# Thirteen feature tables and one matmul a column for a convolution's matrices; a fourth product buffer; one ring for x, y and d

## What was changed

- The three products of a column (low by high, high by high, high by low) are put side by side in the rows of one matmul, as each column needs at most 42 features: 13 tables of up to 126 rows hold the features so. A column takes one matmul; 16 of the 192 columns (those of two of the fourteen row offsets) take two: 208 matmuls a chunk.
- The tables are built once a chunk: a matrix `pick` (112 x 1664 float32, by DMA into m_top before it is filled) gathers the features in 13 float32 matmuls, ScalarE copies them with a mask to a float32r part, VectorE subtracts. All must be done before the first piece.
- The basis has 48 blocks a chunk instead of 54, with 32 to 128 rows each (4,224 rows instead of 5,792, of 2,048 bytes), the small ones first. The first four come during stage_mix. The d loads of the first five channels stand between the basis blocks 8 to 40.
- G_RING (product buffers) goes from 3 to 4. The rings of xs (stage_spectra), y (stage_mix, was 6), d (stage_conv, 5) and xr (stage_out, was 6) share one buffer of 5 slots; the last channels' slots are filled with x for stage_out while stage_conv still runs. stage_mix no longer waits for its last stores at its end.

```diff
+SLOTS, B_RING, SPAN = 5, 4, 1024
...
-def stage_mix(nc, keep, scratch):
+def stage_mix(nc, io, keep, scratch):
...
-    X_RING, Y_RING = 4, 6
+    X_RING, Y_RING = 4, SLOTS
...
-            for k in range(Y_RING):
-                sp.wait_ge(stored[k], all_stored(k, STEPS * CT // Y_RING))
+                if n == STEPS * CT // 2:
+
+                    for k in range(B_RING):
+                        block = keep["shared"][:, k * PIECE * 128:(k + 1) * PIECE * 128].rearrange("p (c f) -> p c f", f=128)
+                        sp.dma_start(block[0:32], io["basis"][k][0:32]).then_inc(keep["basis_in"][k], 16)
...
 def stage_conv(nc, io, keep, scratch):
...
-    G_RING = 3
+    G_RING = 4
...
+            def load_pick(t):
+
+                wait(sp, top_done, t)
+                sp.dma_start(pick, io["pick"]).then_inc(pick_in, 16)
...
                 wait(sp, basis_cast, n - B_RING + 1)
-                sp.dma_start(basis[0:rows(n), n % B_RING], io["basis"][n % BLOCKS][0:rows(n)]).then_inc(basis_in[n % B_RING], 16)
-            for n in range(B_RING):
+                rows = order[n % PIECES][2]
+                sp.dma_start(basis[0:rows, n % B_RING], io["basis"][n % PIECES][0:rows]).then_inc(basis_in[n % B_RING], 16)
+            load_pick(0)
+            sp.dma_start(masks[:], io["masks"]).then_inc(masks_in, 16)
+            def load_span(n):
+
+                wait(sp, low_set, HID - D_RING + (n - HID) % D_RING + 1)
+                wait(sp, small_in, HID - D_RING + (n - HID) % D_RING + 1)
+                sp.dma_start(d[0:DIM, n].rearrange("p s n -> p (s n)")[:, 0:SPAN], io["x_tiles"][:, n * SPAN:(n + 1) * SPAN]).then_inc(keep["x_in"][n], 16)
...
+            for n in range(B_RING, PIECES):
                 load_basis(n)
-            for t in range(D_RING):
-                load(t)
-            for n in range(B_RING, BLOCKS):
-                load_basis(n)
+                if n == B_RING:
+                    for k in range(SLOTS):
+                        sp.wait_ge(keep["y_stored"][k], stores[k])
+                if n % 8 == 0 and n // 8 <= D_RING:
+                    load(n // 8 - 1)
             for t in range(HID):
                 if t % CHUNK and t + D_RING < HID:
                     load(t + D_RING)
+                if t + D_RING >= HID:
+                    load_span(t % D_RING)
...
+            def build(chunk, b):
+
+                pe.wait_ge(pick_in, 16 * (chunk + 1))
+                wait(pe, built, chunk * len(BUILDS) + b - MAKE_RING + 1)
+                first, last, _ = BUILDS[b]
+                for k in range(first, last):
+                    ins = pe.matmul(view(ps[:], b % MAKE_RING * 1024 + (k - first) * 256, [[1, 2 * CHUNK]]), pick[0:KFEAT, k],
+                                    keep["base"][0:KFEAT, chunk * 2 * CHUNK:(chunk + 1) * 2 * CHUNK], start=True, stop=True, skip_group_check=True)
+                ins.then_inc(built_ps, 1)
+
             def make(n):
 
                 wait(pe, made[n % 2], (n - MAKE_RING) // 2 + 1)
-                chunk, k = divmod(n, PIECES)
-                groups = (0, 1) if k >= SINGLE else (1,) if NROW <= k * PIECE < NROW + NSIDE else (0,)
-                block = chunk * BLOCKS + k + max(0, k - SINGLE)
-                for h in groups:
-                    pe.wait_ge(basis_cast, block + 1)
-                    for c in range(PIECE):
-                        for part in range(2):
-
-                            first, last = h == groups[0] and part == 0 and c % 2 == 0, h == groups[-1] and part == 1
-                            ins = pe.matmul(view(ps[:], n % MAKE_RING * 1024 + c * 256, [[1, 2 * CHUNK]]), cast[:, block % C_RING, c],
-                                            keep["feat"][part][:, h, chunk * CHUNK:(chunk + 1) * CHUNK].rearrange("p t s -> p (t s)"),
-                                            start=first, stop=last, skip_group_check=True)
-                    block += 1
+                pe.wait_ge(built, (n // PIECES + 1) * len(BUILDS))
+                pe.wait_ge(basis_cast, n + 1)
+                for c, used in enumerate(order[n % PIECES][1]):
+                    for k in used:
+                        ins = pe.matmul(view(ps[:], n % MAKE_RING * 1024 + c * 256, [[1, 2 * CHUNK]]), cast[:, n % C_RING, c], table(k),
+                                        start=(k == used[0]), stop=(k == used[-1]), skip_group_check=True)
                 ins.then_inc(made_ps, 1)
...
@@ -736,8 +792,10 @@
 
                 wait(sp, summed, n - RING + 1)
                 sp.dma_start(g[:, k, :, 0:size], dram(scratch["g"], at, [[GROW, DIM], [DIM * GROW, 2], [1, size]])).then_inc(g_in[k], 16)
-                wait(sp, out_st[k], 16 * (n // RING))
-                sp.dma_start(xr[:, k, 0:size], io["x_tiles"][:, at:at + size]).then_inc(x_in[k], 16)
+                if n >= SLOTS:
+                    slot = n % SLOTS
+                    wait(sp, out_st[slot], 16 * (n // SLOTS))
+                    sp.dma_start(xr[slot][:, 0:size], io["x_tiles"][:, at:at + size]).then_inc(x_in[slot], 16)
```

More of the change, by code:

```diff
@@ L50, with piece_order @@
 EPS = 1e-5
+SLOTS, B_RING, SPAN = 5, 4, 1024
+def piece_order():
+    order = []
+    for k, table in ((2, 2), (3, 3), (1, 4), (0, 11)):
+        order += [(NROW + k * P8 + h, ((table,),) * PIECE, 32) for h in (0, PIECE)]
+    for e, rows in enumerate((32, 48, 64, 96, 112, 128)):
+        for n, table in ((13 - e, 0), (e, 1)):
+            order += [((13 - n) * P8 + h, ((table,),) * PIECE, rows) for h in (0, PIECE)]
+    for n in (6, 7):
+        order += [((13 - n) * P8 + h, ((11, 12),) * PIECE, 128) for h in (0, PIECE)]
+    for p, (mid, left, right) in enumerate(((2, 3, 4), (5, 7, 9), (6, 8, 10))):
+        order += [(NROW + NSIDE + p * P8 + h, ((mid,),) * PIECE, 128) for h in (0, PIECE)]
+        order.append((NROW + NSIDE + 24 + p * P8, ((mid,), (mid,), (mid,), (left,)), 128))
+        order.append((NROW + NSIDE + 24 + p * P8 + PIECE, ((left,), (right,), (right,), (mid,)), 128))
+    return order
 def wait(eng, sem, value):
@@ L85, in stage_spectra @@
         xhat, w_parts = keep["xhat"], keep["w_parts"]
-        xs = sb("xs", [DIM, X_RING, STEP])
+        xs = [keep["ring"][0:DIM, k].rearrange("p s n -> p (s n)")[:, 0:STEP] for k in range(SLOTS)]
+        xs += [keep["shared"][0:DIM, k * STEP:(k + 1) * STEP] for k in range(X_RING - SLOTS)]
         xp = sb("xp", [128, P_RING, GP, DIM])
@@ L243, in _ @@
                     pe.wait_ge(products, 2)
[L245 to L248, removed]
+                    pe.matmul(ps[:, FEAT, 0:HID], sel3[:], q3[:, 0], start=True, stop=True)
+                    for k in range(3):
+                        pe.matmul(ps[:, FEAT, HID:2 * HID], sel5[:, k], q5[:, 0, k], start=(k == 0), stop=(k == 2))
                     for ct, (bank, at) in enumerate(FILT_AT):
@@ L328, in all_stored @@
         def all_stored(slot, times):
-            return 16 * times * len(runs[slot % CT])
+            return 16 * sum(len(runs[(slot + k * Y_RING) % CT]) for k in range(times))
         @block.sync
@@ L404, in stage_conv @@
         OUT, TOP = (0, O_RING), 6
-        d = sb("d", [128, D_RING, 2, NPATCH])
+        d = keep["ring"]
         y_high = sb("y_high", [128, H_RING, 2, OWN], F32R)
@@ L426, in stage_conv @@
         d_in = [sem(f"d_in{k}") for k in range(D_RING)]
-        basis_in = [sem(f"basis_in{k}") for k in range(B_RING)]
+        basis_in = keep["basis_in"]
         made_ps, made = sem("made_ps"), [sem("made_dve"), sem("made_act")]
@@ L439, in stage_conv, with table, build_ps, build_high @@
         block = ctx.enter_context(nc.Block())
[L442 to L452, removed]
         def keep_piece(eng, copy, n):
-            k = n % PIECES
+            col = order[n % PIECES][0]
             eng.wait_ge(made_ps, n + 1)
             for store, first, size in ((m_row, 0, NROW), (m_side, NROW, NSIDE), (m_top, NROW + NSIDE, NTOP)):
-                if first <= k * PIECE < first + size:
-                    own_at = k * PIECE - first
+                if first <= col < first + size:
+                    own_at = col - first
                     out = store[:, :, own_at:own_at + PIECE]
             copy(out, view(ps[:], n % MAKE_RING * 1024, [[1, 2 * CHUNK], [256, PIECE]])).then_inc(made[n % 2], 1)
+        def table(k):
+            return tab[:, k] if k < 8 else tab_more[:, k - 8]
+        def build_ps(b):
+            return view(ps[:], b % MAKE_RING * 1024, [[256, BUILDS[b][1] - BUILDS[b][0]], [1, 2 * CHUNK]])
+        def build_high(b):
+            first, last, _ = BUILDS[b]
+            return spare[:, TABLES * 128 + first * 2 * CHUNK:TABLES * 128 + last * 2 * CHUNK].bitcast(F32R).rearrange("p (n c) -> p n c", c=2 * CHUNK)
         def own_patches(t):
@@ L524, in _ @@
                 if t % CHUNK == 0:
-                    for k in range(BLOCKS if t else 0):
-                        load_basis(t // CHUNK * BLOCKS + k)
+                    if t:
+                        load_pick(t)
```

(76 more changed lines are left out.)

97 lines of the change are left out of this document (52 added, 45 removed).

## The program it belongs to

```python
x = groupnorm(x)                                   # 4 x 96 x 256 x 256, 32 groups
x = einsum('oc,bchw->bohw', w_in, x)               # 96 -> 384 channels
xf = rfft2(8x8 patches of x) * fft_filt            # a filter per channel and frequency
x = irfft2(xf)
x12 = dwconv3x3(x, w_dw)                           # depthwise, 384 channels
x1, x2 = x12[:, :192], x12[:, 192:]
x = gelu(relu(dwconv3x3(x1, w_dw3))) * relu(dwconv5x5(x2, w_dw5))
out = x_in + einsum('oc,bchw->bohw', w_out, x)     # 192 -> 96 channels
```

## Where the time went without the edit

| what | value |
|---|---|
| time, median of 3 runs | 1140.12 us (1137.36 to 1141.33) |
| the profiled execution's own time | 1134.94 us |
| its span on the slowest core | 1133.4 us |
| busy: PE, DVE, ACT, POOL | 971.3, 651.4, 598.2, 432.0 us |
| matmuls that make matrices (L547) | 864, 432 a chunk |
| y_d<-y, a store of 544 KB in stage_mix, from issue to landing | 5.5 us |
| xr<-in_x_tiles and g<-g_d in stage_out, from issue to landing | 16.6 and 19.9 us |
| HBM read and written | 196.58 and 93.00 MB |

### One profiled run, no edit

One profiled execution on the slowest core, in us unless ns is written; L12 is line 12 of the kernel. 1 busy time (PEld: TensorE's weight loads), 2 busy tenths in 40 slices (PEclk: granted clock), 3 DMA queues, 4 the chain that ended last, 5 costly groups with the idle time before them and its releaser, 6 DMA issues. The chain is left out here.

```text
span 1133.4 us, 25900 instructions; the slowest of 8 cores (1118.8 to 1133.4 us)
## 1 busy us (share of the span) xinstructions
PE 971.3 (86%) x7464; PEld 865.6 (76%) x7464; DVE 651.4 (57%) x864; ACT 598.2 (53%) x912; POOL 432.0 (38%) x891
## 2 busy tenths in 40 slices
PE   4586599999389899999999697999999995887787
PEld 4586599898279899999999697999999995222222
DVE  3376677666134677787777244787777773222222
ACT  3265466565233566666666233666666663433333
POOL 0000000000345667776776455677667672000000
PEclk9699699999689899999999798999999998989889
DMA  9996399999975799999999774999999995999997
GB/s 233 266 266 170 95 348 343 330 334 341 242 202 182 185 255 266 278 265 262 275 269 265 199 219 134 254 265 271 262 263 264 263 271 156 301 318 314 303 300 249
DMA packets 128727, 291.30 MB, mean 257 GB/s; under 512 B 24324, under 2 KB 49503, under 8 KB 128576
## 3 DMA queue, kind: packets, MB, share of 16 engines
q1 hardware_dynamic: 121424, 264.68, 82.5%
q10 hardware_dynamic: 7168, 24.97, 7.4%
HBM read 196.58 MB, written 93.00 MB: 255 GB/s over the span
## 5 line engine op out<-in xcount | busy, mean ns | idle before, releaser
L561 PE MATMUL psC<-y_high,mat_high 128*128 128x256 f32 x1152 | 338.7, 294 | 17.4 <-POOL d_top L708 12.3
L561 PE MATMUL psC<-y_low,mat_high 128*128 128x256 f32 x1152 | 322.4, 280 | 0.0
L561 PE MATMUL psC<-y_high,mat_low 128*128 128x256 f32 x1152 | 322.1, 280 | 0.0
L645 DVE TENSOR_TENSOR y_low<-d,y_high 128x1024 fp32r<-128x1024 f32 x192 | 236.7, 1234 | 77.4 <-ACT y_high L605 65.6
L561 PEld LDWEIGHTS psC<-y_high,mat_high 128*128 128x128 f32 x1152 | 219.1, 190 | 20.8 <-issue 19.9
L561 PEld LDWEIGHTS psC<-y_high,mat_low 128*128 128x128 f32 x1152 | 220.1, 191 | 0.0
L561 PEld LDWEIGHTS psC<-y_low,mat_high 128*128 128x128 f32 x1152 | 218.4, 190 | 0.0
L605 ACT CAST y_high<-d 128x1024 fp32r<-128x1024 f32 x192 | 200.4, 1044 | 2.0 <-DMA d<-y_d 0.8
L766 PE MATMUL psD<-g,w_out 96*96 96x512 f32 x268 | 136.6, 663 | 43.4 <-ACT g L747 41.6
L619 ACT ACTIVATE shared<-psC 128x272 f32<-128x272 f32 x192 | 76.4, 398 | 175.4 <-DMA g_d<-shared 133.0
L766 PEld LDWEIGHTS psD<-g,w_out 96*96 96x96 f32 x268 | 45.7, 179 | 133.5 <-issue 133.4
(11 more groups left out here) (91 smaller groups left out, 1635.3 us busy)
## 6 DMA issues: line engine op xcount, KB each, us to landing
d<-y_d SPq DMA_DIRECT2D x384, 271.8 KB, 5.2
y_d<-y SPq DMA_DIRECT2D x64, 544.0 KB, 5.5
g<-g_d SPq DMA_DIRECT2D x33, 768.0 KB, 19.9
g_d<-shared SPq DMA_DIRECT2D x192, 104.0 KB
y_d<-y SPq DMA_DIRECT2D x64, 272.0 KB, 5.1
xp<-in_x_patches SPq DMA_DIRECT2D x17, 768.0 KB, 14.3
xr<-in_x_tiles SPq DMA_DIRECT2D x33, 384.0 KB, 16.6
out<-xr ACTq DMA_DIRECT2D x33, 384.0 KB, 7.6
```

What stands on the lines that cost most here:

```text
L561: pe.matmul(out[:, j * NT:(j + NJ - 1) * NT], mat[mk][:, t // 2 % 2, start:start + 128], parts[yk][:, q % 2 * (NJ - 1) * NT:(q % 2 + 1) * ...
L645: v.tensor_tensor(split(y_low, t % L_RING), own_patches(t), split(y_high, t % H_RING).bitcast(F32), ALU.subtract).then_inc(low_set, 1)
```

## A guess before measuring

With TensorE's work halved, the load path was to pace the making of matrices; stage_out was DMA-bound. Savings of 12 (second chunk), 21 (first) and 4 (stage_out), less 1 (stage_mix), gave 36 us: 1104 us, likeliest 1102, range 1087 to 1119.

## Measured

Change in run time: -1.6%.

The changed kernel takes 1118.53 us (median of four runs, 1117.29 to 1122.57) against 1138.74 us for the kernel before in the same measurement: a ratio of 0.9835, 95% interval 0.9814 to 0.9856, or 18.8 us less (16.4 to 21.2); the two medians lie 20.2 us apart. The sum of the prediction was 36 us, its likeliest time 1102 us. The ratios here are those of the fast runs (in some executions the cores of one die are granted a lower clock and the kernel is slower), the medians of whole kernels in the experiments are over all runs, and for the run with the tables built once, whose profiled execution had one such die, the stage times are those of the other die's four cores.

What follows compares the result with a forecast made beforehand.

Steps and rivals of the forecast that it cites:

- Second making: Making of the matrices for the second chunk: the load path sets the pace, 42 us for 48 blocks against 57 us.
- Second chunk as a whole: From the last tile through the second round of making matrices: saving about 12 us.
- The gap: From the last tile to the next making of matrices: about 13 us against 7 us, for pick load and table builds.
- the ten blocks that get ready: Before the second round of making matrices: ten basis blocks get ready during pick load and table builds, within about 12 us saved.
- First chunk: First round of making matrices: a wait behind d loads closes partly and the drain of stores is hidden, saving about 21 us.
- not waiting for the last stores: Between stage_mix and the first making of matrices: the drain of the stores is hidden, part of about 21 us saved.
- the hole of 11 us: First round of making matrices: the 11.14 us wait behind five d loads closes partly, part of about 21 us saved.
- The product buffer: Tiles of stage_conv: a fourth product buffer brings nothing, as TensorE is full there.
- The last stage: stage_out, bound by DMA: moving 2 MB of x earlier is 6 us, of which 4 counted, as its ring is shorter.
- The mixing: stage_mix: loses about 1 us with five slots.
- The clock: Making of matrices: TensorE, half idle, granted 1.2 GHz, takes most of the gain, 1146 us; all slower outcomes together 0.04.

## Looking back

### Why the prediction was right in its direction and wrong in its size

The sum of the terms was 36 us less, and 1102 us was called likeliest, 38 us below the time known then; measured were 1118.53 us, some 19 us less. The direction held, and the time lies at the very end of the stated range (1087 to 1119 us), but the size was half. That it is not further off is partly luck: the costs missed in the first chunk and a gain put at nothing, that of the product buffer, went against each other.

**What the time came from.** The main cause of the gain is that the makings of the matrices got 27 us shorter in their two rounds (65.9 to 52.5 and 57.4 to 43.9 us), and they did so because 11 fewer basis blocks were left to load and cast once the matmuls of a making began, 42 for 53: 48 blocks are used instead of 54, and six instead of one are cast by then. The pace of a block hardly changed (second making: 1.07 us before, 1.02 after; 11 blocks at 1.07 us are 11.8 us of its 13.5). That TensorE had half of the matmuls was the small part. With every matmul issued twice (416, where the kernel before had 432) the makings took 56.4 and 46.5 us, still 20.4 us less than before in the two, so with the new blocks in place the halving was worth 3.9 and 2.6 us. The five blocks that are cast earlier were dearly bought: while the tables are built the gaps ahead of the two makings grew by 4.3 and 8.1 us, which is what leaves about 15 us of the 27; the tiles gave another 5.3. No run kept the old blocks with the new matmuls, or the reverse with the old sizes; how the 20.4 us split between fewer, shorter and earlier blocks is counted from the traces and not shown by a run.

That the loads hold the making is shown by runs. At most 4 blocks are under way at a time, and a slot goes round in the landing (3.5 us for 256 KB) and a cast (0.61 us), about 1.0 us a block. With 3 blocks under way instead of 4 the two makings took 17.2 us more (61.2 and 52.4 us) and the whole was back at the time of the kernel before (ratio 1.0008). With all blocks cut to 32 rows they took 21.4 us less (42.5 and 32.5 us) and the whole 1099.56 us. With half or all of the matmuls doubled the second making stayed at 45.5 and 46.5 us. The Trainium skill, SBUF — State Buffer, section "The DMA setup-cost knee", says that each transfer pays a roughly fixed 2 us whatever its bytes, with a fit of 2 us plus the bytes at 436 GB/s. By that fit, as an estimate, 256 KB would land in 2.6 us and 64 KB in 2.2. The trace has 3.5 us, with three others under way, and 1.8 us: a quarter of the bytes takes half of the time, so that a large part is fixed agrees, but the sizes do not, and the measurement decides.

**Second making, nearly right.** That the loads would set the pace once TensorE had half of the work was right. 42 us were estimated for 48 blocks paced by them; 43.9 us were measured, though six of the blocks were already cast and four landed, which the sum had counted as a further gain.

**Second chunk as a whole, off by half.** 12 us were forecast, measured are 5.4 (10.4 + 57.4 to 18.5 + 43.9 us). Two terms were mis-sized. The gap was to grow by 6 us, from 7 to 13, and grew by 8.1. And the ten blocks that get ready while the tables are built were counted as time won: the sum of 12 us needs about 3 us for them on top of the 42, and with the tables of the second chunk left out, and with them the time to get ready, the making grew by only 2.4 us, from 43.6 to 46.0 on the same four cores. In that run gap and making lost 7.1 us together. The matrix that gathers the features is issued behind the last stores (616.6 us on core 5, where the tiles' last full-sized matmul starts at 612.8), its first product starts at 623.6 us, and the first matmul of the making at 631.8 us, as it waits for all 13 tables.

**First chunk, the step that failed most.** 21 us were forecast, 9.1 measured (16.9 + 65.9 to 21.2 + 52.5 us), which is 11.9 us of the miss. Two steps failed. The prediction counted the load and the building of the tables only in the second chunk and put them at nothing in the first. But they are built here too: from GpSimd's first instruction of the stage to the first matmul of the making it is 7.4 us before and 16.7 us after (289.5 to 306.2 us on the core of the profile), 9.3 us more, which ate the some 5 us won by not waiting for the last stores (the gap grew by 4.3 us). And it expected the hole of 11 us, in which the basis waits behind the loads of five channels, to close in part. It only moved: the first making is longer than the second by 8.5 us before (65.9 and 57.4) and by 8.6 us after (52.5 and 43.9), by 8.8 and 10.0 us in the runs with three slots and short blocks. The times of the casts show where it went. In the changed kernel the loads of the five channels stand behind every eighth block from the ninth on; at the last four of them four casts took 5.4, 6.8, 7.2 and 6.5 us (casts 17 to 20, 25 to 28, 33 to 36 and 41 to 44, median of the cores), where the same casts of the second making, without such loads, took 3.7, 4.0, 5.1 and 4.3 us: 8.8 us more in all. The four between took 3.9, 3.9, 4.1 and 4.0 us. So the hole was cut in pieces of about 2 us and little of it was saved; no run took the loads away.

**The product buffer, wrong.** The prediction said that a fourth buffer for products brings nothing, as TensorE is full while the tiles run. The ring sizes alone, put into the kernel before, made the tiles 5.4 us shorter in the two chunks and the whole 6.7 us (ratio 0.9941, interval 0.9917 to 0.9965). ScalarE's wait for the stores, 52 us of 220 before, was gone. TensorE was not quite full: in 400 us of tiles on one core it was busy for 391.6 us before, 395.8 with the ring sizes alone and 396.4 in the changed kernel. Those pauses are most of what the buffer gave back; the way from ScalarE's wait to them was not followed. In the changed kernel the tiles are 5.3 us shorter, over a quarter of the gain.

**The last stage, wrong.** 4 us were to come from the x loads moved ahead, measured is 0.2 us, while the shorter ring alone cost 0.3 us. With the same code this stage took 162.2 to 165.7 us in the runs, so a gain of a few us may hide in that; that it is bound by transfers alone is in doubt, as the rate went down with the bytes (309 GB/s before and 301 after, mean of 955 to 1105 us on one core). It stays open.

**The mixing, too small.** 1 us was forecast, 3.3 measured; the ring of 5 alone gave 1.0. The rest was not found.

**The clock, a way to lose that came, and cost nothing that the runs show.** The prediction feared that TensorE, half idle, would be granted 1.2 GHz. It was: 0.50 in the stretch with 38 matmuls in 10 us, 0.72 in that with 43, 0.92 in that with 53, and 1.00 where 57 ran. The Trainium skill, TensorE: Matmul & The Clock Gate, section "What's actually happening", gives the clock two levels, 1.2 and 2.4 GHz, by how busy the engine has been; these rows agree with the two levels, 0.72 and 0.92 being means of stretches in which it changed. In the kernel before, 24 matmuls ran in 5 us at 0.50 (635 to 640 us), 0.21 us each. So 4 matmuls a block at half clock are 0.84 us, just below the 1.0 us of a load, and the second making with half of the matmuls doubled, which ran mostly at 1.00, was not faster.

Together: the forecast was too hopeful by 11.9 us in the first chunk, 6.6 in the second, 3.8 in the last stage and 2.3 in the mixing, and did not see the 5.3 us of the tiles. That makes 19.3 us; the last matmul came 17.9 us earlier, 18.1 less than the 36 of the sum, and the rest is in small steps not named.

### What to carry to other kernels

Halving an engine's work gives back only what lies between it and the next limit: here 224 matmuls fewer a round, some 25 us of TensorE's time, were worth 2.6 to 3.9 us, and the blocks left out with them were worth more. Work out the round trip of the load ring (landing plus release, divided by the slots) and multiply it by the blocks still to come before you count the gain, and if it is near, shrink the blocks or use fewer first; whether a deeper ring helps was not tried, only that a shallower one hurts. What has to be built before a loop can start is paid in each round in which it is built, the first one too. And a ring on which another engine waits is worth a try even where TensorE looks full: one buffer more made the tiles 5.4 us shorter, in a gain of 18.8.

### What the runs showed of the hardware that was not expected

- A stream of matmuls with new weights each time ran at 92 in 10 us (0.11 us from start to start) with 192 columns at full clock, and the tiles' with 256 columns at 0.114 us (median on core 5): a quarter fewer columns, but only some 3% less time.
- The second making took 43.9 us with 208 matmuls, the granted clock down to 0.50, and 46.5 us with 416 at 1.00: twice the work for 2.6 us.
- With 3 transfers under way instead of 4 one of 256 KB landed after 3.0 us instead of 3.5: a part of a load's landing time is the others in the queue, so cutting the ring by a quarter cost a fifth of the rate (about 230 to 180 GB/s).
